# First block table moved into the last attention batch, scatters fed from two buffers, input loads and weight folding reordered

## The edit

- Loads: the first 512 columns of xT are issued ahead of the query weights; `spread` goes to the SyncE queue behind the first x rows.
- Start: keys' weights are folded first, then the mean of the gate weights, then the query weights into `psG`. The value fold moves behind the keys of batch 0 (`fold_values`), its copies on VectorE and ScalarE too.
- In every batch ScalarE now copies the second half of the Gram matrix (`gram_copy(1)`) behind `r_hi` and `r_rest`; before, both halves came ahead of them.
- The five parts of the first block table move from pass b == B into batch 7: 0 and 1 ahead of `means`, 2 behind `scale_logits`, 3 and 4 between `r_hl` and the copy of the second half of `mixed`.
- `rows` and `pos` become two buffers, even and odd batches. The second half of batch 5 is scattered in batch 7; the last four pieces of batch 6 between the first transposed blocks; the eight pieces of batch 7 before the stores of blocks 3, 4, 6, 7, 9, 10, 12, 13, in place of 5 to 12.
- The routing of batch 7 is done at blocks 0 to 4 in place of 0 to 6, and the late table at 5 to 9 in place of 7 to 11.

```diff
+PIECE_AT = {3: 0, 4: 1, 6: 2, 7: 3, 9: 4, 10: 5, 12: 6, 13: 7}
-        rows = sb("rows", [P, TILES, TOPK, ROW])
+        rows_2 = [sb(f"rows{i}", [P, TILES, TOPK, ROW]) for i in range(2)]
-        pos = sb("pos", [P, TILES, TOPK], I32)
+        pos_2 = [sb(f"pos{i}", [P, TILES, TOPK], I32) for i in range(2)]
 # SyncE
+            sp.dma_start(xT_raw[:, 0:S], xT[:, 0:S]).then_inc(in_x0, 16)
             sp.dma_start(wqkvT_sb[:, 0:CH, :], wqkv_v[:, 0:CH, :]).then_inc(in_fold_q, 16)
-            sp.dma_start(xT_raw[:, 0:S], xT[:, 0:S]).then_inc(in_x0, 16)
...
             sp.dma_start(x_raw[:, 0:TILES, :], x_v[:, 0:TILES, :]).then_inc(in_xr0, 16)
+            sp.dma_start(spread_raw[:, :, :], consts[:, _C["spread"][0]:C_COLS].rearrange("p (c d) -> p c d", d=P)).then_inc(in_spread, 16)
 # GpSimd
-                if b == B:
-                    pool.wait_ge(m_pe, 2 * B)
-                if b >= 3:
+                if 3 <= b < B:
                     scatter(b - 3, range(TILES, PIECES))
                 if b >= 2:
-                    scatter(b - 2, range(TILES if b < B else PIECES))
+                    scatter(b - 2, range(TILES))
+                if b == B - 1:
+                    pool.wait_ge(g_pe, 2 * b + 1)
+                    scatter(b - 2, range(TILES, PIECES))
...
+            for n in range(2):
+                pool.wait_ge(e_T, n + 1)
+                scatter(B - 2, (TILES + 2 * n, TILES + 2 * n + 1))
             for n in range(NBLK):
-                if 5 <= n < 5 + PIECES:
-                    scatter(B - 1, (n - 5,))
+                if n in PIECE_AT:
+                    scatter(B - 1, (PIECE_AT[n],))
                 store(n)
 # TensorE
+            def fold_values():
+
+                pe.wait_ge(in_fold_v, 48)
+                pe.wait_ge(cast, 6)
+                pe.wait_ge(gwc_ready, 1)
+                for cc in range(CH):
+                    if cc == 4:
+                        pe.wait_ge(fold_lo, 3)
+                    last = mm((psO, psS, psG[:, 0, :], psG[:, 1, :])[cc // 2][:, cc % 2 * 256:(cc % 2 + 1) * 256],
+                              wqkvT_sb[:, 2 * CH + cc, :], woutd[:, cc, :, :], start=True, stop=True)
...
                 if cur:
+                    if b == 0:
+                        fold_values()
                     for c in range(CH // 2):
                         queries(c)
...
-                if n == 6:
+                if n == 4:
                     ranks(B - 1)
 # ScalarE
-                    for h in range(2):
+                    def gram_copy(h):
                         act.wait_ge(g_pe, 2 * b + h + 1)
                         if h == 0:
                             act.wait_ge(m_pe, 2 * b)
                         hi(gm[:, h * 512:(h + 1) * 512], psG[:, h, :]).then_inc(g_done, 1)
+
+                    gram_copy(0)
                     act.wait_ge(n_step, N_STEPS * (b + 1))
                     act.wait_ge(r_l, b)
                     hi(r_hi[:, :], rn[:, 1, :]).then_inc(r_h, 1)
                     hi(r_rest[:, :], rn[:, 1, :], scale=con("take")[:, 1:2]).then_inc(r_h, 1)
+                    gram_copy(1)
                     act.wait_ge(m_pe, 2 * b + 1)
 # VectorE
-                    if b == B and c < 5:
-                        early_table(c)
-                    if old and c == (1 if cur else 5):
+                    if old and c == 1:
                         router.pick()
-                    if old and c == (2 if cur else 6):
+                    if old and c == 2:
                         router.mark()
-                    if old and c == (5 if cur else 7):
+                    if old and c == 5:
                         router.weigh()
...
+                if b == B - 1:
+                    early_table(0)
+                    early_table(1)
                 if cur and prev:
                     means(p)
                     scale_logits(p)
+                if b == B - 1:
+                    early_table(2)
...
+                    if b == B - 1:
+                        early_table(3)
+                        early_table(4)
                     mixed_second()
```

More of the change, by code:

```diff
@@ L202, in program @@
         rn_space = rn[:, :, :].rearrange("p a s -> p (a s)")
-        past_e = [rn[0:1, a, :] for a in range(2)]
         qn_space = qn[:, :, :].rearrange("p a s -> p (a s)")
-        past_l = [qn_space[0:1, a * 704:(a + 1) * 704] for a in range(2)]
+        past = [qn_space[0:1, a * 704:(a + 1) * 704] for a in range(2)]
         rows_T = r_rest[:, :]
@@ L222, in program @@
         psS = pb("psS", [P, 512])
-        psV = [psG[:, 0, :], psG[:, 1, :], psO[:, :], psS[:, :]]
         bankA = [psA[:, i // 2, i % 2 * 512:(i % 2 + 1) * 512] for i in range(4)]
@@ L249, in program @@
             sem(n) for n in ("ksum_done", "ks_done", "n_pe", "n_step", "qn_done", "o_pe", "zT_done"))
-        z_pe, l_pe, c_pe, st_step, ln_step, x1_done, route, exp_done, scattered, table = (
-            sem(n) for n in ("z_pe", "l_pe", "c_pe", "st_step", "ln_step", "x1_done", "route", "exp_done", "scattered", "table"))
+        z_pe, l_pe, c_pe, st_step, ln_step, x1_done, route, exp_done, table = (
+            sem(n) for n in ("z_pe", "l_pe", "c_pe", "st_step", "ln_step", "x1_done", "route", "exp_done", "table"))
         e_x, e_w, e_out = ([sem(f"{n}{u}") for u in range(ROW_SLOTS)] for n in ("e_x", "e_w", "e_out"))
@@ L259, in program @@
         warmed, ends, padded, filled_rows = sem("warmed"), sem("ends"), sem("padded"), sem("filled_rows")
+        scattered_2 = [sem(f"scattered_{i}") for i in range(2)]
         scattered_last, cleared_row = [sem(f"scattered{o}") for o in (B - 2, B - 1)], sem("cleared_row")
@@ L323, in _ @@
             sp.wait_ge(table, 2)
-            sp.wait_ge(scattered, 16 * TILES * TOPK * SAFE)
+            for which in scattered_2:
+                sp.wait_ge(which, 16 * TILES * TOPK * SAFE // 2)
             for n in range(SLOTS):
@@ L394, in scatter @@
                     j, k = i // TOPK, i % TOPK
-                    pool.indirect_dma_start(xs, bass.IndirectOffsetOnAxis(ap=pos[:, j, k:k + 1], axis=0),
-                                            rows[:, j, k, :], None).then_inc(scattered if o < SAFE else scattered_last[o - SAFE], 16)
+                    pool.indirect_dma_start(xs, bass.IndirectOffsetOnAxis(ap=pos_2[o % 2][:, j, k:k + 1], axis=0),
+                                            rows_2[o % 2][:, j, k, :], None).then_inc(scattered_2[o % 2] if o < SAFE else scattered_last[o - SAFE], 16)
             pool.wait_ge(xT_h, 1)
@@ L439, in _ @@
             pe.wait_ge(in_fold, 48)
[L440 to L450, removed]
+            for c in range(CH):
+                last = mm(psA[:, 1, c * P:(c + 1) * P], wqkvT_sb[:, CH + c, :], wfd[:, :], start=True, stop=True)
+            last.then_inc(fold_pe, 1)
             pe.wait_ge(in_c, 16)
             pe.wait_ge(in_small, 64)
[L454 to L457, removed]
+            mm(psS[:, 0:E], con("ones"), gw[:, :], start=True, stop=True).then_inc(mean_pe, 1)
+            pe.wait_ge(in_fold_q, 16)
+            for c in range(CH):
+                last = mm(psG[:, c // 4, c % 4 * P:(c % 4 + 1) * P], wqkvT_sb[:, c, :], wfd[:, :], start=True, stop=True)
+            last.then_inc(fold_pe, 1)
+            def fold_values():
[7 more added lines that the diff above has]
+                              wqkvT_sb[:, 2 * CH + cc, :], woutd[:, cc, :, :], start=True, stop=True)
+                    if cc in (1, 3, 7):
+                        last.then_inc(fold_pe, 1)
             def logits(p):
@@ L486, in keys @@
                         pe.wait_ge(kT_done, CH * b + c - 1)
+                    if b == 0 and c % 4 == 0:
+                        pe.wait_ge(fold_lo, 1 + c // 4)
                     at = slice(c * P, (c + 1) * P)
@@ L495, in turn_keys @@
                         pe.wait_ge(m_second, b)
+                    if c == 1 and b == 0:
+                        pe.wait_ge(fold_lo, 2)
                     if c >= 2:
@@ L549, in gram @@
                             pe.wait_ge(k_l, CH * (b + 1))
+                            if b == 0:
+                                pe.wait_ge(fold_hi, 4)
                         else:
@@ L561, in mix @@
                     pe.wait_ge(g_done, 2 * b + half + 1)
+                    if b == 0:
+                        pe.wait_ge(fold_lo, 5)
                     for i in range(H // 2):
@@ L657, in _ @@
             act.dma_start(bf_col[DH:P, :], bf.rearrange("(d a) -> d a", a=1)).then_inc(in_small, 16)
-            act.dma_start(spread_raw[:, :, :], consts[:, _C["spread"][0]:C_COLS].rearrange("p (c d) -> p c d", d=P)).then_inc(in_spread, 16)
             act.wait_ge(zero_ready, 1)
@@ L663, in _ @@
             hi(xT_hi[:, :], xT_raw[:, 0:S]).then_inc(xT_h, 1)
-            for i, (to, src) in enumerate(((wk_hi[:, :], psA[:, 1, :]), (wq_hi[:, :], psA[:, 0, :]),
-                                           (vo[:, 0:1024], psG[:, :, :].rearrange("p a s -> p (a s)")))):
```

(73 more changed lines are left out.)

## What the kernel has to compute

```python
# x: 8 sequences of 512 rows of 128; 16 heads of 64; 8 experts, 2 chosen for each row
q, k, v = split(x @ W_qkv)                      # each (8, 16, 512, 64)
q, k = relu(q @ W_f + b_f), relu(k @ W_f + b_f)
out = einsum(q, einsum('bhnd,bhne->bhde', k, v)) / (q . k.sum(rows) + 1e-6)
x = layernorm(x + out @ W_out + b_out)
p, idx = top_k(softmax(x @ gate_w.T), 2)
h = gelu(x @ w1[idx] + b1[idx])                 # 512 wide
x = layernorm(x + sum_k p_k * (h @ w2[idx] + b2[idx]))
```

## Where the time went without the edit

| | us |
|---|---|
| measured, median of 3 (478.64 to 479.99) | 479.8 |
| the profiled execution's own time | 477.69 |
| its span in the profile | 475.9 |
| TensorE busy in the span | 439.9 (92%) |
| busy VectorE / ScalarE / GpSimd | 300.7 / 273.1 / 162.7 |
| first fold matmul; value fold starts (granted clock 0.50 from 16 to 20 us) | 6.82; 16.55 |
| load of the first x rows (SyncE queue): issued; to landing | 8.74; 8.3 |
| chain of waits: queries of batch 0 from | 35.77 |
| chain of waits: first `qn` of pass b == B; `zT`; last batch's logits | 292.66; 305.98; 307.76 |
| one expert block on TensorE, in the chain of waits | 3.73 |

### Profiler output for the unedited kernel

The page is one execution under the profiler, slowest core; times in us unless marked ns, Lnnn a source line. Parts: engine busy times, 40 slices in busy tenths (PEclk is TensorE's granted clock), DMA queues, the critical chain, the costliest instruction groups (busy, mean ns, idle before and its releaser), DMA issues.

```text
span 475.9 us, 8126 instructions
## 1 busy us (share of the span) xinstructions
PE 439.9 (92%) x2608; PEld 345.6 (73%) x2608; DVE 300.7 (63%) x895; ACT 273.1 (57%) x530; POOL 162.7 (34%) x164
## 2 busy tenths in 40 slices
PE   4689999999999999999999998799999999999940
PEld 4567777777776777677677665399999899999940
DVE  2274766886986976976967968754652223236784
ACT  1285655756665665666665662268555555555682
POOL 1111101113422421432332233074777555455550
PEclk9799999999999999999999999989999999999995
DMA  8920000000000000000000000498895997799443
GB/s 242 309 73 0 2 1 1 0 7 17 25 11 13 23 19 7 23 25 0 23 25 1 23 25 23 128 318 253 228 277 173 319 259 250 233 323 305 156 134 111
DMA packets 34442, 52.19 MB, mean 110 GB/s; under 512 B 4943, under 2 KB 24788, under 8 KB 34272
## 3 DMA queue, kind: packets, MB, share of 16 engines
q1 hardware_dynamic: 25152, 40.23, 28.0%
q0 software_dynamic: 4544, 8.54, 5.0%
q10 hardware_dynamic: 4704, 2.91, 2.0%
HBM read 39.82 MB, written 12.75 MB: 110 GB/s over the span
## 4 chain that ended last, share of the span: by engine, by line
PE 83%; DVE 6%; DMA 4%; issue 3%; POOL 2%; SPq 1%; ACT 1%; POOLq 0%; DVEq 0%; ACTq 0%
PE psA L623 13%; PE psO L521 11%; PE psG L632 7%; PE psA L434 6%; PE psA L436 6%; PE psA L435 6%; PE psA L500 6%; PE psS L632 5%; PE psG L434 3%; PE psG L541 3%; PE psG L435 3%; PE psG L436 3%; PE psA L564 3%; PE psG L512 3%; DMA x<-wout 2%
## 5 line engine op out<-in xcount | busy, mean ns | idle before, releaser
L395 POOL DMA_INDIRECT expert_rows<-rows,pos x64 | 62.7, 979 | 116.7 <-DVE pos L1011 91.1
L419 POOL DMA_INDIRECT expert_results<-q_act,kT x56 | 55.3, 987 | 41.7 <-DVE q_act L1118 30.7
L651 ACT ACTIVATE kT<-psA,bf_col 128x512 f32<-128x512 f32 x64 | 44.0, 687 | 40.1 <-PE psA L436 39.7
L521 PE MATMUL psO<-qn,mixed 128*128 128x512 f32 x128 | 65.8, 599 | 0.4 <-DVE qn L1042 0.4
L651 ACT ACTIVATE q_act<-psA,bf_col 128x512 f32<-128x512 f32 x64 | 43.9, 690 | 22.9 <-PE psA L436 22.8
L1042 DVE TENSOR_TENSOR qn<-q_act,psG 128x512 f32<-128x512 f32 x64 | 42.9, 680 | 5.0 <-PE psG L512 5.0
L800 DVE TENSOR_TENSOR k_lo<-psA,k_hi 128x512 fp32r<-128x512 f32 x64 | 43.6, 683 | 4.0 <-ACT k_hi L651 3.3
L500 PEld LDWEIGHTS psA<-cst,kT 128*128 128x128 f32 x256 | 30.9, 140 | 15.1 <-ACT kT L651 7.1
L434 PE MATMUL psA<-xT_hi,wk_hi 128*128 128x512 f32 x64 | 41.0, 641 | 0.3 <-issue 0.3
L774 ACT ACTIVATE q_act<-psA,xT_raw 128x256 f32<-128x256 f32 x84 | 34.6, 471 | 11.4 <-PE psA L623 10.8
L623 PE MATMUL psA<-r_rest,xT_raw 128*128 128x256 f32 x168 | 41.0, 389 | 0.0
(11 more groups left out here) (178 smaller groups left out, 920.1 us busy)
## 6 DMA issues: line engine op xcount, KB each, us to landing
xT_raw<-w SPq DMA_DIRECT2D x21, 578.0 KB, 4.5
x_raw<-w SPq DMA_DIRECT2D x18, 578.0 KB, 5.4
kT<-expert_rows SPq DMA_DIRECT2D x28, 132.0 KB, 5.0
x<-expert_results SPq DMA_DIRECT2D x5, 512.0 KB, 5.5
xT_raw<-xT SPq DMA_DIRECT2D x1, 1792.0 KB, 10.4
q_act<-wqkvT SPq DMA_DIRECT2D x3, 512.0 KB, 6.7
rn<-expert_rows SPq DMA_DIRECT2D x11, 132.0 KB, 4.0
out<-x ACTq DMA_DIRECT2D x5, 256.0 KB, 2.4
```

The costliest lines, as they stand in the source:

```text
L395: pool.indirect_dma_start(xs, bass.IndirectOffsetOnAxis(ap=pos[:, j, k:k + 1], axis=0), rows[:, j, k, :], None).then_inc(scattered if o < ...
L419: pool.indirect_dma_start(ys, bass.IndirectOffsetOnAxis(ap=xrow[r][:, c, D:D + 1].bitcast(I32), axis=0), yrow[u][:, c, :], None, bounds_ch ...
L521: mm(psO[:, :], mixed[:, c, :], qn[:, c % 4, :], start=c == 0, stop=c == CH - 1).then_inc(o_pe, 1)
L651: return act.activation(out_, in_, func, **kw)
```

## Forecast, written ahead of the run

The prediction took TensorE, 92% busy, to bound the kernel. From 479.8 us it subtracted 4.3 (start) and 2.9 (end of attention), added 4.9 (batches) and 2.0 (block 17), giving 479.5 us, range 474.5 to 483.5.

## On the chip

Change in run time: +0.67%.

The change makes the kernel slower: 482.1 us, median of 11 runs (480.8 to 485.29), against 479.61 us (477.34 to 480.32, 11 runs) before. The ratio is 1.0067, 95% interval 1.0045 to 1.0089, that is 3.2 us (2.2 to 4.3). The two profiled executions lie further apart than the medians: 482.88 against 477.69 us, spans 481.0 against 475.9.

A forecast was written before the change was run, and what follows sets the result against it.

The forecast's parts named there:

- The second Gram copy: Batches 0 to 6: TensorE's second mix waits for the copy behind r_hi and r_rest; 0.7 us a batch, 4.9 us lost.
- The start: Kernel start: keys begin about 8.6 us sooner, the value fold returning ahead of the queries costs about 4.3; net gain 4.3.
- the way to slower: Kernel start: TensorE idles for x rows, first keys at half clock, gain only 1 us; 482.8 us; chance of slower 0.28.
- The end of attention: First normalisation to zT: about 5.8 us table work moved, parts 3 and 4 return 2.3; last logits 2.9 us sooner.
- Block 17: TensorE's wait for block 17's rows: last scatter, behind block 12's store, moves from 363.99 to 366.0; 2.0 us lost.
- The sum: Whole kernel: 479.8 - 4.3 - 2.9 + 4.9 + 2.0 = 479.5 us; chance 0.30 of staying within 0.3%.
- The rival that was named: Kernel start: idle TensorE and half-clock keys leave 1 us gain, other terms unchanged; 482.8 us; chance of slower 0.28.

## Review

### Why the prediction missed: right in three terms, wrong at the start

The forecast was 479.5 us, no real change; the measured time was 482.1, 0.67% slower (0.45 to 0.89). The main cause of the loss is the place of the second Gram copy, ScalarE's copy of the second half of the Gram matrix out of PSUM. Behind two more ScalarE instructions (r_hi and r_rest) it holds up the second half of every batch's mix, the product of the Gram matrix and the folded value weights, and costs 5.8 us over seven batches. From the first mix of batch 0 to that of batch 7 the trace has 241.39 us before and 247.21 after. With this move made alone in the kernel before, the stretch took 247.17 us and the kernel 8.0 us more (5.6 to 10.4). With it undone in the changed kernel the stretch took 241.55 us; the kernel gained 2.0 us when nothing else was undone and 5.9 when the old places of the scatters were back too, and why these two differ stays open. The second cause is the last scatter: TensorE's wait for block 17's rows grew from 0.72 to 3.35 us, and with the old places of the scatters it was gone and the kernel 3.4 us faster. Against both stand gains of 1.6 us at the start and 2.1 at the end of attention.

Term by term, forecast against the two traces:

- *The second Gram copy: +4.9 forecast, +5.8 seen.* Right in mechanism; 0.7 a batch was 0.83. ScalarE cannot let the finished Gram half pass: in batch 6 the last Gram product began at 258.01 and the copy only at 259.39, behind r_rest at 258.78. The Trainium skill, page "TensorE: Matmul & The Clock Gate", section "Architectural detail: the array is 16× 32×32, not 1× 128×128", says that ScalarE and VectorE take their queue strictly first in, first out. The trace agrees with that.
- *The start: -4.3 forecast, -1.6 seen.* This is the step that failed, the largest error of the sum. The forecast had the keys 8.6 us sooner and the value fold, moved behind them, giving 4.3 back. Up to the first query product this was near: the last transposes of the keys began 7.0 us sooner (27.42, before 34.44), the fold took 3.3 (four of its matmuls 1.03 us at the full clock, not the 1.23 read from a row that began at a clock of 0.50), and the first query product came 3.7 us sooner (31.15, before 34.83). Then the forecast followed the fold on TensorE alone and left out where its result lies: in the PSUM banks that the first Gram product needs. ScalarE empties them only behind eight query activations. TensorE waited 1.78 us, and the first Gram product came only 1.65 us sooner (38.75, before 40.40). With ScalarE's copy moved ahead of the query activations the way from the first x rows to the first mix was 26.45 us, against 28.50 in a kernel that has the copy late and the same start otherwise, both without a fall of the clock there: 2.05 of the 2.7 that were missing. Most of the rest is the clock: TensorE's wait of 2.65 us for the x rows was followed by a granted clock of 0.52 from 18 to 20 us and 0.63 from 20 to 22. The forecast had named this as the way to slower, with a loss of 3.3; it came, smaller, at 0.6 to 0.8 us (29.06 us from `x_hi`, ScalarE's first use of the x rows, to the mix after, and 29.05 and 29.34 in two more kernels with the same loads, against 28.50 without it).
- *The end of attention: -2.9 forecast, -2.1 seen.* Right in kind, too large in size. Table parts 3 and 4 leave TensorE idle for 2.00 us, and outputs limit what follows. Of the 2.1 only some 1.4 belong to the table (an estimate): with the Gram copy early again, the product behind that gap came 0.7 us later after the mix (6.12 in place of 5.44). The forecast also left out that the clock can fall behind such a gap: four other kernels with the moved table lost about 1.4 to 2.4 us there (17.67 us from mix to logits in one, in place of 16.21).
- *Block 17: +2.0 forecast, +2.6 seen.* Right. The chain of waits runs through the last scatter (368.32), its landing and block 17's load (371.61) to 374.55. The last scatter comes behind the two stores of block 12, at 365.73 and 367.02. GpSimd waited until 361.89 for block 11's result, and the two stores of block 11, a scatter, and the two stores of block 12 fill the time from there (five indirect DMAs, 1.29 us each from start to start). Before, GpSimd ran behind by its own load: from 353.5 to 364 us its indirect DMAs followed one another with 0.30 us between them and no longer wait, and the last scatter stood at 363.99.
- *The sum.* The forecast had -0.3, the traces have -1.6 + 5.8 - 2.1 + 3.0 = +5.1 (the 3.0 is the whole stretch behind the logits), the medians +2.5 and the ratio +3.2. All four terms erred to the same side, the start most (2.7 of 5.4). The traces' +5.1 contains some luck of single executions: among four kernels with the same start, the first mix came between 43.88 and 47.47 us, as the first x rows landed. The gap between 5.1 and 3.2 is put down to that without proof.

The rival that was named, a start that gains only 1 us, gave 482.8 us and so came close to the 482.1 measured. That was partly luck: the start did gain little (1.6), but more for the banks than for the clock. With order, scatters and value copy mended, the rest of the change was worth having: 471.94 us, a ratio of 0.9834 (0.98 to 0.9867) to the kernel before.

### What to carry to other kernels

When two instructions change places on an engine that works in order, list for each who waits for it and when. Here TensorE had waited for the result of the pair moved forward (r_hi and r_rest) only once, in batch 7 (0.71 us), while the second half of the mix needed the copy moved back within 0.9 us of the first half's start in every batch. When a product moves to another time, follow its PSUM banks as well as its operands: here the next user waited 1.78 us for the copy that empties them, which ScalarE's program had put behind eight other instructions. Two losses that lie in different stretches are best undone together as well as alone: here they gave 2.0 and 3.4 us alone and 9.3 together.

### What was not expected of the hardware

The granted clock of TensorE does not follow from the length of a gap alone. Behind the gap at the moved table it stayed at 1.00 (2.4 GHz) in two executions with a gap of 2.00 and 1.99 us (the kernel after, and the one with the value copy first), and fell to 0.50 (1.2 GHz) behind one of 1.99 us in the kernel with the scatters back, and behind 2.71 us in three kernels. In the kernel after it fell later, to 0.50 from 312 to 314 us, when TensorE had been busy for only 0.39 of the 2 us from 308 to 310, in the wait ahead of the last batch's logits. The kernel before has the same fall there (0.39 busy from 306 to 308, then 0.50 from 310 to 312), but the kernel with the old Gram order, the old places of the scatters and the value copy moved ahead has not (0.39 busy from 302 to 304, clock 1.00 behind it). That kernel took 166.47 us from the logits to the end; the one without the move of the value copy has the fall and took 167.72, so it costs about 1.3 us. The wait at block 17 cost no clock after (3.35 us), but it did with the old Gram order alone (2.98 us), and most in the kernel with the value copy first (3.04 us):

```profile
368.00:370.00 2.00, 0.00 (x0) 0.00 (x0) 0.57 (x2) 0.00 (x0) 0.92 (x2) 0.86 0.39 107
370.00:372.00 2.00, 1.51 (x5) 1.32 (x6) 0.00 (x0) 0.38 (x1) 1.31 (x2) 0.50 0.94 244
372.00:374.00 2.00, 2.00 (x7) 1.53 (x6) 0.00 (x0) 0.84 (x2) 0.00 (x0) 0.50 1.03 333
374.00:376.00 2.00, 2.00 (x10) 1.91 (x9) 0.00 (x0) 0.84 (x2) 0.00 (x0) 0.50 0.98 323
```

From the logits to the end that kernel took 173.73 us against 171.09 after. The Trainium skill, page "TensorE: Matmul & The Clock Gate", section "What's actually happening", calls the number of slow matmuls at the start of a kernel "run-variable". These traces show something like it within a kernel: a gap of the same length costs clock in one execution and none in another, though the executions are of kernels that differ elsewhere.

The landing of the first x rows (as read from the start of `x_hi`, which waits for it) moved between 15.38 and 18.13 us among six kernels whose loads are the same. It comes at the end of a stretch in which the DMA engines are busy throughout (share 1.03 to 1.21 in the windows from 10 to 18 us of the kernel after). It passes on to the first mix: 2.05 us more (15.38 to 17.43) became 2.61 (43.88 to 46.49), of which 0.56 goes with the low clock.
